# A transformer stage with its loop written out and an order of its own for each of four units

**Profiler page.** One profiled execution on the slowest core, in us unless ns is written; L12 is line 12 of the kernel. 1 busy time (PEld: TensorE's weight loads), 2 busy tenths in 40 slices (PEclk: granted clock), 3 DMA queues, 4 the chain that ended last, 5 costly groups with the idle time before them and its releaser, 6 DMA issues.

```text
span 2399.4 us, 97687 instructions
## 1 busy us (share of the span) xinstructions
PE 2130.7 (89%) x37811; PEld 1550.6 (65%) x37853; DVE 1890.5 (79%) x5776; ACT 1465.4 (61%) x3309; POOL 1280.9 (53%) x1352
## 2 busy tenths in 40 slices
PE   5889899873899999999999999999999999999995
PEld 3666666652566666666666666666666666666663
DVE  4666666543898888888888888888888888888882
ACT  1333323321577777777777777777777777777774
POOL 4011101111766666666676666666666766666661
PEclk9876756655999999999999999999999999999997
DMA  2000000001110002000011001100011000110000
GB/s 72 2 2 2 2 2 2 2 2 58 64 30 27 23 27 65 29 26 24 28 63 30 23 27 58 33 29 23 27 58 36 23 27 25 34 35 23 27 23 22
DMA packets 44932, 68.07 MB, mean 28 GB/s; under 512 B 14804, under 2 KB 22668, under 8 KB 43664
## 3 DMA queue, kind: packets, MB, share of 16 engines
q1 hardware_dynamic: 43648, 65.42, 8.9%
q10 hardware_dynamic: 1168, 1.06, 0.1%
HBM read 21.37 MB, written 1.05 MB: 9 GB/s over the span
## 4 chain that ended last, share of the span: by engine, by line
PE 25%; DVE 24%; issue 13%; ACT 10%; DVEq 2%; POOL 1%; ACTq 0%; SPq 0%; DMA 0%; POOLq 0%
PE p_b L943 3%; PE p_qk L833 3%; DVE t_cosp L1198 3%; PE p_so L929 3%; DVE t_sinp L1200 3%; DVE t_ss L1211 3%; PE p_v L996 3%; DVE t_smax L1234 3%; DVE t_psm L1248 3%; ACT L1130 2%; DVE t_sinp L1199 2%; PE p_t L884 2%; PE p_so L907 2%; PE p_v L959 2%; PE p_v L848 2%
## 5 line engine op out<-in xcount | busy, mean ns | idle before, releaser
L1346 POOL TENSOR_TENSOR t_qkn<-t_cosp,t_rn 128x512 f32<-128x512 f32 x384 | 392.2, 1042 | 420.1 <-DVE t_rn L1228 420.1
L1337 POOL TENSOR_TENSOR t_cosp<-t_cosp,t_sinp 128x512 f32<-128x512 f32 x384 | 492.8, 1286 | 135.9 <-DVE t_sinp L1200 135.9
L833 PE MATMUL p_qk<-t_wqkv,t_xs 128*128 (+1 forms) x768 | 384.0, 604 | 31.2 <-DMA t_wqkv<-in_wqkv 16.7
L1198 DVE TENSOR_TENSOR t_cosp<-p_qk,t_tab 128x512 f32<-128x512 f32 x384 | 263.0, 685 | 79.8 <-ACT t_sq L1030 58.0
L580 POOL TENSOR_TENSOR hs<-h,halves 128x8 f32<-128x8 f32 x256 | 53.3, 208 | 486.3 <-DVE h L471 486.3
L323 PEld LDWEIGHTS p_gates<-hh,whp 128*128 128x128 bf16 x5100 | 172.6, 103 | 153.5 <-DVE hh L469 141.9
L907 PEld LDWEIGHTS p_so<-t_pT,t_vp 64*64 64x64 f32 x6144 | 162.9, 134 | 144.9 <-issue 144.9
L323 PE MATMUL p_gates<-hh,whp 128*128 128x8 f16 x5100 | 187.2, 169 | 74.7 <-DVE hh L469 74.5
L833 PEld LDWEIGHTS p_qk<-t_wqkv,t_xs 128*128 128x128 f32 x768 | 138.3, 190 | 163.8 <-issue 150.8
L1370 POOL TENSOR_TENSOR t_prob<-t_prob,t_pinv 128x512 f32<-128x512 f32 x192 | 208.7, 1087 | 4.8 <-DVE t_pinv L1252 4.8
L943 PE MATMUL p_b<-t_oT,t_wo 128*128 128x256 f32 x768 | 197.6, 380 | 2.1 <-issue 2.1
(11 more groups left out here) (188 smaller groups left out, 5197.3 us busy)
## 6 DMA issues: line engine op xcount, KB each, us to landing
t_vp<-t_vn SPq DMA_DIRECT2D x192, 192.0 KB, 2.4
t_wqkv<-in_wqkv SPq DMA_DIRECT2D x6, 1536.0 KB, 7.3
t_vp<-t_vn SPq DMA_DIRECT2D x192, 32.0 KB, 2.0
t_wo<-in_wo SPq DMA_DIRECT2D x6, 512.0 KB, 3.8
t_w<-in_w SPq DMA_DIRECT2D x6, 342.0 KB, 3.0
w<-in_e_w SPq DMA_DIRECT2D x2, 1024.0 KB
t_w<-in_w SPq DMA_DIRECT2D x6, 171.0 KB
xT<-in_xT SPq DMA_DIRECT2D x4, 256.0 KB, 5.8
```

What stands on the lines that cost most here:

```text
L833: pe.matmul(p_qk[j][:], xs[:, j * 128:(j + 1) * 128], wqkv[:, bass.ds(base, QK)], start=True, stop=True).then_inc(qk_mm, 1)
L1198: dve.tensor_tensor(c, q, table(0, 0, HD), ALU.mult)
L1337: pool.tensor_tensor(cosp[:, j, :], cosp[:, j, :], sinp[:, j, :], ALU.add).then_inc(add_ok, 1)
L1346: pool.tensor_tensor(qkn[:, j, :].rearrange("p (h d) -> p h d", d=HD), cosp[:, j, :].rearrange("p (h d) -> p h d", d=HD), rn[:, j, :].unsq ...
```

**Old kernel.**

- time, median of 3: 2397.62 us
- the profiled execution: 2401.24 us, span 2399.4 us
- TensorE busy (matmul): 2130.7 us, 89%
- VectorE busy: 1890.5 us, 79%
- ScalarE busy: 1465.4 us, 61%
- GpSimd busy: 1280.9 us, 53%
- instructions executed: 97687

**Computes.**

```python
for i in range(6):
    x = attn_layer(shift_tokens(x), Wqkv[i], q_scale[i], k_scale[i], Wo[i]) + x
    x = ffn_layer(shift_tokens(x), ln_g[i], ln_b[i], W1[i], b1[i], W2[i], b2[i]) + x

def attn_layer(x, Wqkv, qs, ksc, Wo):
    q, k, v = heads(x @ Wqkv)
    q, k = l2norm(q) * qs, l2norm(k) * ksc
    q = q * cos * scale + rotate_half(q) * sin * scale
    k = k * cos / scale + rotate_half(k) * sin / scale
    # windows of 32 queries against 64 keys
    out = softmax(where(mask, -big, 8 * q @ k.T)) @ v
    return merge(out) @ Wo

def ffn_layer(x, g, bln, W1, b1, W2, b2):
    xn = (x - mean(x)) / sqrt(var(x) + 1e-5) * g + bln
    a, gate = split(xn @ W1 + b1)
    return a * gelu(gate) @ W2 + b2
```

**Change tried.** The loop is written out: every pass n has its own instructions on TensorE, ScalarE, VectorE and GpSimd (the queue that issues the DMAs keeps its loop). Each engine's `unit` now has four branches, one for each g, each with its order of the steps. The two squares of ScalarE, `copies_in` and `squares_back`, become one function `square`; the list `ROTATE_FIRST`, which would swap their order, is empty. Some functions that no branch calls are added too (`exps_late`, `sums_late`, `divide_late`, and `turned` and `turned_k` for VectorE). The orders below show each step by its name; the guards `if has(...)` are left out.

```diff
-ScalarE, all g: copies_in turned_out turned turned_k squares_back feed_forward values_in
-  normalised inverse_norms up_out(2,0) turned_probs exps up_out(3,2) gelu up_out(2,1) variance
+g0: square1 turned_out turned turned_k square0 values_in inverse_norms turned_probs exps gelu
+g1: square1 turned turned_out turned_k square0 values_in inverse_norms exps turned_probs variance
+g2: square1 turned_out turned turned_k square0 values_in normalised inverse_norms
+    turned_probs exps up_out(2,0) up_out(2,1)
+g3: square1 turned_out turned turned_k square0 feed_forward inverse_norms values_in
+    turned_probs exps up_out(3,2)
-TensorE, all g: project values turn project_v scores turn_probs mean out_proj feed_forward down
+g0: project values turn project_v scores turn_probs out_proj
+g1: project values turn project_v scores out_proj down turn_probs feed_forward
+g2: project values turn turn_probs project_v scores out_proj feed_forward
+g3: project values turn project_v scores mean out_proj turn_probs feed_forward
-VectorE, all g: inverse_deviation 0 1 2, rotate0, inverse_deviation 3, rotate1 length1 length0
-  shift maxima differences norms centred sums residual ffn_residual
+g0: rotate0 rotate1 length1 length0 maxima differences norms sums residual
+g1: rotate0 rotate1 length1 length0 maxima differences norms sums ffn_residual residual
+g2: rotate0 inverse_deviation0 rotate1 inverse_deviation1 length1 inverse_deviation2
+    inverse_deviation3 length0 maxima differences norms sums residual
+g3: rotate0 rotate1 length1 length0 maxima differences norms shift residual sums centred
-GpSimd, all g: rotated0 hidden feed_forward rotated1 normalised0 normalised1 divide
+g0: rotated0 rotated1 normalised0 normalised1 feed_forward divide
+g1: rotated0 hidden rotated1 normalised0 divide normalised1
+g2, g3: rotated0 rotated1 normalised0 normalised1 divide
```

The code of the loop and of the square:

```diff
-            for n in range(3):
+            for n in range(NS + 3):
                 for g in range(GROUPS):
                     unit(n, g)
-            with eng.Fori(3, NS) as n:
-                for g in range(GROUPS):
-                    unit(n, g)
-            for n in range(NS, NS + 3):
-                for g in range(GROUPS):
-                    unit(n, g)
...
+            def square(n, g, j):
+                u = 4 * n + g
+                if j == first_square(g):
+                    if has(n, g, 1):
+                        act.wait_ge(ss_ok, u)
+                if j == 1 and g not in ROTATE_FIRST:
+                    act.wait_ge(qk_mm, u * TILES + 2)
+                else:
+                    act.wait_ge(rot_ok, u * TILES + j + 1)
+                act.activation(sq[:, j, :], p_qk[j][:], ACT.Square).then_inc(sq_ok, 1)
```

More of the change, by code:

```diff
@@ L36 @@
 LAG = 2
+ROTATE_FIRST = ()
 def front(nc, io, x1, hs):
@@ L716, in schedule, with first_square @@
         def schedule(eng, unit):
-            for n in range(3):
+            for n in range(NS + 3):
                 for g in range(GROUPS):
                     unit(n, g)
-            with eng.Fori(3, NS) as n:
-                for g in range(GROUPS):
-                    unit(n, g)
-            for n in range(NS, NS + 3):
-                for g in range(GROUPS):
-                    unit(n, g)
+        def first_square(g):
+            return 0 if g in ROTATE_FIRST else 1
         def seq(n, p0, p1, t0, t1):
@@ L823, in project @@
                     pe.wait_ge(in_w, 16 * loads(n, 0))
-                base = g * GC if whole(n) else ((n >> 3) & 1) * (GROUPS * GC) + g * GC
+                base = ((n >> 3) & 1) * (GROUPS * GC) + g * GC
                 before = has(n, g, 1)
@@ L999, in unit @@
             def unit(n, g):
[L1000 to L1014, removed]
@@ L1015, in unit @@
-                feed_forward(n, g)
-                down(n, g)
+                if g == 0:
+                    if has(n, g, 0):
+                        project(n, g)
+                    if has(n, g, 3):
+                        values(n, g)
+                    if has(n, g, 1):
+                        turn(n, g)
+                    if has(n, g, 0):
+                        project_v(n, g)
+                    if has(n, g, 1):
+                        scores(n, g)
+                    if has(n, g, 2):
+                        turn_probs(n, g)
+                    if has(n, g, 3):
+                        out_proj(n, g)
+                elif g == 1:
+                    if has(n, g, 0):
+                        project(n, g)
+                    if has(n, g, 3):
+                        values(n, g)
+                    if has(n, g, 1):
+                        turn(n, g)
+                    if has(n, g, 0):
+                        project_v(n, g)
+                    if has(n, g, 1):
+                        scores(n, g)
+                    if has(n, g, 3):
+                        out_proj(n, g)
+                    down(n, g)
+                    if has(n, g, 2):
+                        turn_probs(n, g)
+                    feed_forward(n, g)
+                elif g == 2:
+                    if has(n, g, 0):
+                        project(n, g)
+                    if has(n, g, 3):
+                        values(n, g)
+                    if has(n, g, 1):
+                        turn(n, g)
+                    if has(n, g, 2):
+                        turn_probs(n, g)
+                    if has(n, g, 0):
+                        project_v(n, g)
+                    if has(n, g, 1):
+                        scores(n, g)
+                    if has(n, g, 3):
+                        out_proj(n, g)
+                    feed_forward(n, g)
+                else:
+                    if has(n, g, 0):
+                        project(n, g)
+                    if has(n, g, 3):
+                        values(n, g)
+                    if has(n, g, 1):
+                        turn(n, g)
+                    if has(n, g, 0):
+                        project_v(n, g)
+                    if has(n, g, 1):
+                        scores(n, g)
+                    mean(n, g)
+                    if has(n, g, 3):
+                        out_proj(n, g)
+                    if has(n, g, 2):
+                        turn_probs(n, g)
+                    feed_forward(n, g)
@@ L1023, in _ @@
             act.wait_ge(zero_ok, 1)
-            def copies_in(n, g):
+            def square(n, g, j):
                 u = 4 * n + g
[L1027 to L1034, removed]
+                if j == first_square(g):
+                    if has(n, g, 1):
+                        act.wait_ge(ss_ok, u)
+                if j == 1 and g not in ROTATE_FIRST:
+                    act.wait_ge(qk_mm, u * TILES + 2)
+                else:
+                    act.wait_ge(rot_ok, u * TILES + j + 1)
+                act.activation(sq[:, j, :], p_qk[j][:], ACT.Square).then_inc(sq_ok, 1)
             def values_in(n, g):
@@ L1060, in turned_k @@
                 act.wait_ge(kT_mm, u + 1)
+                if has(n, g, 2):
+                    act.wait_ge(s_mm, u)
                 act.activation(kT[:, :, WIN:WIN + T], p_b[:].rearrange("p (a t) -> p a t", a=2), ACT.Copy).then_inc(kT_ok, 1)
@@ L1068, in exps, with exps_late @@
                 act.activation(prob[:, (g + 1) % 2], ssub[:].rearrange("p a q c -> p (a q) c"), ACT.Exp).then_inc(exp_ok, 1)
+            def exps_late(n, g):
+                u = 4 * n + g - 2
+                act.wait_ge(sub_ok, u + 1)
+                if has(n, g, 4):
+                    act.wait_ge(pT_mm, u - 1)
+                act.activation(prob[:, g % 2], ssub[:].rearrange("p a q c -> p (a q) c"), ACT.Exp).then_inc(exp_ok, 1)
             def turned_probs(n, g):
@@ L1132, in unit @@
             def unit(n, g):
[L1133 to L1157, removed]
+                if g == 0:
+                    if has(n, g, 0):
+                        square(n, g, 1)
+                    if has(n, g, 3):
+                        turned_out(n, g)
+                    if has(n, g, 1):
+                        turned(n, g)
+                    if has(n, g, 1):
+                        turned_k(n, g)
+                    if has(n, g, 0):
+                        square(n, g, 0)
+                    if has(n, g, 0):
+                        values_in(n, g)
+                    if has(n, g, 0):
+                        inverse_norms(n, g)
+                    if has(n, g, 2):
+                        turned_probs(n, g)
+                    if has(n, g, 1):
+                        exps(n, g)
+                    gelu(n, g)
+                elif g == 1:
+                    if has(n, g, 0):
+                        square(n, g, 1)
+                    if has(n, g, 1):
+                        turned(n, g)
+                    if has(n, g, 3):
+                        turned_out(n, g)
+                    if has(n, g, 1):
+                        turned_k(n, g)
+                    if has(n, g, 0):
+                        square(n, g, 0)
+                    if has(n, g, 0):
```

(215 more changed lines are left out.)

**Forecast.** TensorE's 2.34 us idle per 36.57 us pass capped the gain, with a circle through VectorE and ScalarE holding the pass; 1.5 us less VectorE idle, four fifths kept, 1.2 us x 48 = 58 us, gave 2347 us (2310 to 2395).

**Outcome.** The edit hardly moved the run time (+0.43%).

The kernel became slightly slower: 2410.36 us (median of 6, 2406.77 to 2415.7) against 2400.67 us (median of 6, 2396.07 to 2405.4), a ratio of 1.0043 with a 95% interval of 1.0023 to 1.0062. The forecast was 2347 us and a range of 2310 to 2395 us.

The account below looks back on a forecast made before the run.

Parts of the forecast that it names:

- Moving the inverse deviation and the input shift reorders VectorE's work but removes none.: VectorE's order in each pass: these two moves were taken to remove no work, and put at no gain in the sum.
- About 1.5 us of VectorE's idle time per pass goes, and some four fifths of it reach the end.: VectorE, per pass: 0.85 + 0.33 + 0.3 us of idle time goes; 1.2 us of it shortens each of 48 passes, 58 us.
- The register work: Loop's register work goes when written out: 0.33 us ahead of the first rotation, a few tenths elsewhere.
- The 0.85 us wait for the exponential in unit 2: Unit 2: feed-forward bias copies go behind the exponentials, so the sum of probabilities no longer waits 0.85 us.
- The wait of the same kind that was to be filled in unit 3: Unit 3: the residual goes ahead of the sum and fills such a wait, part of 55.8 us.
- this wait: TensorE waits up to 1.6 us for the turned keys, behind GELU and table loads; claimed to stay.
- Some lost again at the ends.: Some of the 58 us won over 48 passes was expected to be lost at the ends.
- The two ways to a slower kernel: Instruction starvation or late transposes: 1 us more per pass would give 2445 us; slower had chance 0.11.
- starves TensorE of instructions: Written-out program, some tens of thousands of instructions longer, leaves TensorE short of instructions at a few places per pass.
- The second fear: Units 1 and 3: a late transpose of the probabilities stalls the values; with 1 us per pass more, 2445 us.

**Why the prediction was wrong.**

**The main cause.** Writing out the loop won 32 us, and the new orders gave back 41 us, so that the kernel went from 2400.7 to 2410.4 us. The larger part, 31 us, went at one step: VectorE's two copies of the next sequence's input were moved behind the norms in unit 3, and the norms are what releases GpSimd's multiplication of the queries and keys. The second copy then runs against that multiplication and takes 1.06 us in place of 0.29 us, and TensorE waits 0.45 us for it ahead of unit 0. With the copies alone put back a pass fell from 36.56 to 35.85 us and the time from 2410.4 to 2379.6 us; with the copies left there and GpSimd made to wait for them it fell to the same 35.85 us and to 2375.3 us. So the collision is the loss, and not the later place.

The Trainium skill, page "SBUF — State Buffer", section "SBUF: two separate sides", says that GpSimd and VectorE, for some kinds of VectorE instruction, share one pair of ports as an exclusive lock, held for a whole instruction, and that the one that comes second is blocked. The trace agrees: the copy ends 1.19 us after GpSimd's first multiplication of about 1.04 us began, and it takes 0.29 us in the kernels in which GpSimd doesn't multiply at that time.

**"Moving the inverse deviation and the input shift reorders VectorE's work but removes none."** This step failed: the move of the input shift, the two copies, was put at nothing. It made the second copy 0.77 us longer in each pass and added 0.45 us to TensorE's idle time. The duration of an instruction was taken as its own, though it hangs on what GpSimd does meanwhile. In the trace before, the copies ran from 1426.00 us, GpSimd stood idle until 1428.61 us, and the norms that ended its wait were to be seen in the same view:

```profile
1426.00 0.28 DVE L1175 COPY t_xs<-hs 64x256 f32 x1 [0.19 <-issue]
...
1426.30 0.29 DVE L1176 COPY t_xs<-hs 64x255 f32 x1
...
1428.61 2.04 POOL L1346 TENSOR_TENSOR t_qkn<-t_cosp,t_rn 128x512 f32<-128x512 f32 x2 [2.84 <-DVE t_rn L1228]
```

The inverse deviation, of which the same sentence said that its move removes no work, shows the same thing with both signs. Before, its second product ran against GpSimd's division; after, that product is free and the third one runs against GpSimd's addition of the rotated parts (the first two lines are of the kernel before, the others of the kernel after):

```profile
1411.72 1.23 POOL L1370 TENSOR_TENSOR t_prob<-t_prob,t_pinv 128x512 f32<-128x512 f32 x1
1412.08 1.15 DVE L1269 SCALAR_TENSOR_TENSOR t_nv<-t_nv,t_var 128x256 f32<-128x256 f32 x1
```

```profile
1415.95 0.41 DVE L1406 SCALAR_TENSOR_TENSOR t_nv<-t_nv,t_var 128x256 f32<-128x256 f32 x1
1416.11 1.39 POOL L1532 TENSOR_TENSOR t_cosp<-t_cosp,t_sinp 128x512 f32<-128x512 f32 x1 [0.21 <-DVE t_sinp L1314]
...
1416.88 0.90 DVE L1409 SCALAR_TENSOR_TENSOR t_nv<-t_nv,t_erv 128x256 f32<-128x256 f32 x1
```

The second product went from 1.15 to 0.41 us and the third from 0.42 to 0.90 us. That is part of why VectorE's busy time per pass rose by only 0.32 us, from 32.11 to 32.43 us, though the copy grew by 0.77 us.

**About 1.5 us of VectorE's idle time per pass goes, and some four fifths of it reach the end.** This step failed too. The prediction added the loop's register work to the waits that the new orders of units 2 and 3 would take from VectorE. The register work was put at 0.33 us plus a few tenths, and that was right: the loop written out alone took a pass from 36.57 to 35.83 us and the kernel from 2401.4 to 2369.1 us. The 0.85 us wait for the exponential in unit 2 became 0.20 us. The wait of the same kind that was to be filled in unit 3 wasn't there: the 55.8 us of such waits before are 0.85 us in unit 2 and 0.20 us in each of units 0 and 1, in every pass. And the new orders won nothing for a pass: written out, the old ones and the new ones (without the collision) both end at 35.83 to 35.85 us. The gains were added as if one path carried both. Before, the chain of waits ran through VectorE for much of a pass (from 1420.6 to 1436.5 us in the pass from 1400.59 us), and idle time on that chain counted. Only 0.7 us below lay a second circle, through TensorE, in which VectorE's waits in units 2 and 3 have no part. The chain of the kernel with the loop written out alone shows it (start, length, what):

```profile
1409.62 0.60 PE p_a L864 x4
...
1410.73 0.59 ACT t_kT L1055
...
1413.72 0.70 DVE t_ssub L1236
...
1415.09 0.73 ACT L1123
...
1417.25 1.28 ACT L1124
...
1420.12 0.50 ACT t_kT L1055
...
1420.71 0.38 PE p_so L915 x2
...
1433.99 0.86 PE p_qk L827 x2
```

TensorE turns the queries and keys of unit 0 (1409.62), ScalarE copies them (1410.73), TensorE computes scores, VectorE forms the differences (1413.72), ScalarE the exponentials, the GELU follows between its table loads (L1123, L1124), the keys of unit 1 are copied late (1420.12), and from 1420.71 TensorE works almost without a gap until the circle closes. With the copies put back, and on top of that the two table loads taken out and the GELU replaced by a square of the same size, a pass fell from 35.85 to 34.62 us and TensorE's longest wait for the keys from 1.6 to 0.4 us. The prediction named this wait and said that it stays; it didn't draw from it that the pass can't fall below what this circle takes.

**"Some lost again at the ends."** This was right, and larger than thought: the sum allowed some 7 us for it. The filling of the pipeline, from the first projection to the GELU's first table load, grew from 106.0 to 112.9 us; with the copies put back it took 109.7 us. The draining, from the 45th such table load to the end, took 84.5 us before, 81.3 us with the loop written out alone and 87.4 us with the new orders as well. With the copies put back the kernel is still 10.5 us slower than with the old orders written out, at the same pass; in the profiled executions 9.2 us of that lies in these two stretches. Which steps of the new orders cost it there was not tried, so this cause stays open.

**The two ways to a slower kernel.** The prediction feared that the written-out program starves TensorE of instructions. It doesn't: the larger instruction queue brought 4.96 MB in place of 1.26 MB, and all late passes together cost under 2 us. The Trainium skill, page "Runtime: NRT & Kernel Launch", section "Instruction fetch mechanics", says that straight code is fetched ahead while it runs, and that a taken branch out of what has been fetched stalls the engine, which is one reason to unroll. The 32 us that unrolling won agree with it in sign, but not in the reason: in a loop pass of the kernel before (1400.59 to 1437.16 us) no instruction queue moved anything, and what the trace shows is VectorE waiting for the loop's register instructions, 30.5 us in all. The second fear, that the later transposes of the probabilities in units 1 and 3 stall the values, did not come true either: TensorE's multiplications of the values waited 0.6 us in the whole run for the copied probabilities.

**What to carry to other kernels.**

Two changes in one can hide each other: written out alone this kernel gains 1.3%, and its new orders spend that. Before a VectorE instruction is moved, look at what GpSimd is released to do at its new place. In this kernel the copies belonged ahead of the step that releases GpSimd, or GpSimd had to wait for them; either gave back 31 to 35 us. Idle times of an engine add up only as far as the next circle, so find the second-longest one before summing.

**What the runs showed of the hardware.**

VectorE's copy of 64x255 f32 took 0.29 us while GpSimd stood idle and 1.06 us when a GpSimd multiplication of 128x512 f32 had started 0.13 us earlier. With the new orders in the loop, where GpSimd's first multiplication started 0.02 us ahead of the first copy, the two copies took 1.16 and 1.04 us.

TensorE's granted clock fell to 0.53, close to the lower of its two levels (1.2 of 2.4 GHz), in the 3.65 us behind an idle time of 2.11 us; idle times of 1.6 us were followed by a granted clock of 1.00 (1406.20 to 1410.50 us in the kernel before, 1407.19 to 1411.40 us in the kernel after). The low clock was seen with the new orders in the loop, where the projection behind the wait took 2.86 to 3.67 us in the passes looked at, in place of 1.88 us, and a pass 40.65 us against 36.56 us, the loop's register work included. The first copy had moved against GpSimd's multiplication by 0.18 us.
